# A decoder layer on one core: norms, gate and router of each token half take earlier places in every engine's order

## The edit

In every engine's list the layer norms, the gate, the logits and the choice of experts of a token half take earlier places. ScalarE issues the store of the router's weights itself. Raw weight tiles 2 and 3 are loaded into parts of `dt` and `dtu` that the scans of half 0 have finished with, and not into `prob`. The sync engine loads the spread weights of a step after the raw tiles of two steps ahead. The diff is cut to its core:

```diff
-        gu_raw = [wqk_raw[:, :], wv_raw[:, :], prob_flat[:, 0:CH], prob_flat[:, CH:2 * CH]]
+        gu_raw = [wqk_raw[:, :], wv_raw[:, :], dt[:, 0, 0:CH], dt[:, 1, 0:CH]]
...
 # sync engine
-            def store_weights(half):
...
+                    sp.wait_ge(da_done, STATES)
+                    sp.wait_ge(dbu_done, STATES)
+                    for n in (2, 3):
+                        load_gate_up(n)
+                        load_down(n)
...
-            for step in range(3, STEPS):
+            for step in range(4, STEPS):
                 for n in loads_of(step):
                     load_gate_up(n)
-                if step - 1 == HALF_STEPS:
-                    store_weights(1)
-                load_weights(step - 1)
+                load_weights(step - 2)
...
 # GpSimd, tail_head
                 elif a == 15:
                     past_turn_last()
                     split_down(0, True)
+                    split_gate_up(2, True)
+                    split_gate_up(3, True)
                 else:
                     past_turn(p, i)
+                    if a == 14:
+                        norm_scale(1, 0)
...
+            norm_scale(2, 1)
             sum_part(2 * STATES - 2)
-            pool.wait_ge(out_proj, NT)
...
 # ScalarE, pair_act
+                    if a == 15:
+                        copy_logits(0)
                     for b in range(BATCH):
                         hi(pT_hi[:, b, :], gb + pt + b, base + pt + b + 1, cols=3 * P)
...
+                    if a == 13:
+                        norm1_silu(0)
+                    elif a == 14:
+                        norm2(0)
                     if nxt:
                         exps(PRE_ATTN + PAIR_UNITS * p + HALF_UNITS * i + S_U)
+                        if a == 13:
+                            norm1_x1(0)
+                        elif a == 14:
+                            hi_x2(0)
                         normalise(2 * p + i + 1)
...
 # ScalarE, copy_groups
+                act.dma_start(w_blocks[0:HID // BLOCK, s].rearrange("(g k) t -> g k t", g=GROUPS),
+                              w_groups[:, s].unsqueeze(1).to_broadcast([GROUPS, EI // BLOCK, CH])).then_inc(w_stored, 16)
...
 # VectorE, pair_dve
                     if a == 14:
-                        gating(0)
-                    elif a == 15:
-                        lo_x2(0)
+                        stats(1, 0, turned)
...
+                    if a == 15:
+                        scan(1, j + 1)
+                        route_top(0)
+                        times_c(s + 1, j + 1, loads)
...
+                            if a == 14:
+                                lo_x2(0)
...
 # VectorE, after the heads
-            route_top(0)
-            for c in range(NC):
-                hidden(0, c, True)
             stats(0, 1, out_proj)
+            hidden(0, 0, True)
+            scan(0, 2 * STATES - 2)
+            hidden(0, 1, True)
+            times_c_of(2 * STATES - 2)
             scan(1, 2 * STATES - 1)
...
 # TensorE, pair_pe
-                    if tail and a == 15:
-                        turn_x2(0)
+                    if tail and a == 14:
+                        turn_y(0)
+                    elif tail and a == 15:
+                        logits(0)
                     for b in range(BATCH):
...
                         turn_probs(gb + pt + b, b)
+                    if tail and a == 15:
+                        turn_logits(0)
...
 # TensorE, after the heads
+            turn_weights(0)
             gate_up(0, 1)
             gate_up(1, 0)
-            turn_weights(0)
-            gate_up(1, 1)
             pe.wait_ge(groups_d, 1)
             open_acc(0, DK)
+            gate_up(1, 1)
             for step in range(2, FULL0):
                 down(step - 2)
-                if step == 5:
+                if step == 3:
+                    turn_y(1)
+                elif step == 4:
+                    logits(1)
+                elif step == 5:
+                    turn_weights(1)
+                gate_up(step, 0)
+                if step == 4:
                     turn_logits(1)
-                elif step == 7:
+                elif step == 6:
                     pe.wait_ge(groups_d, 2)
                     open_acc(DK, 2 * DK)
-                for c in range(NC):
-                    gate_up(step, c)
-                if step == 2:
-                    turn_y(1)
-                elif step == 3:
+                gate_up(step, 1)
+                if step == 3:
                     turn_x2(1)
-                elif step == 4:
-                    logits(1)
-                elif step == 6:
-                    turn_weights(1)
```

More of the change, by code:

```diff
@@ L200, in decoder_layer @@
         h_hi, h_lo = [q_hi, k_hi], [q_lo, k_lo]
-        prob_flat = prob[:, :, :].rearrange("p b s -> p (b s)")
-        gu_raw = [wqk_raw[:, :], wv_raw[:, :], prob_flat[:, 0:CH], prob_flat[:, CH:2 * CH]]
-        dn_raw = [wo_raw[:, :], inw[:, :], prob_flat[:, 2 * CH:2 * CH + D], prob_flat[:, 2 * CH + D:]]
+        gu_raw = [wqk_raw[:, :], wv_raw[:, :], dt[:, 0, 0:CH], dt[:, 1, 0:CH]]
+        dn_raw = [wo_raw[:, :], inw[:, :], dtu[:, 0, 0:D], dtu[:, 1, 0:D]]
         gu_hi, gu_lo = wqk_hi, wqk_lo
@@ L401, in _ @@
             load_down(0)
-            sp.wait_ge(filled, PRE_UNITS + PAIR_UNITS * (PAIRS - 1) + HALF_UNITS + BATCH)
-            for n in (2, 3):
+            for n in (4, 5, 6, 7):
                 load_gate_up(n)
+            for n in (4, 5):
                 load_down(n)
-            for n in (4, 5):
-                load_gate_up(n)
-            store_weights(0)
             for step in range(2):
                 load_weights(step)
-            for n in (4, 5):
+            for n in (6, 7):
                 load_down(n)
-            for step in range(3, STEPS):
+            for step in range(4, STEPS):
                 for n in loads_of(step):
                     load_gate_up(n)
-                if step - 1 == HALF_STEPS:
-                    store_weights(1)
-                load_weights(step - 1)
+                load_weights(step - 2)
                 for n in loads_of(step):
                     load_down(n)
-            load_weights(STEPS - 1)
+            for step in (STEPS - 2, STEPS - 1):
+                load_weights(step)
             for t in range(NT):
@@ L595, in tail_head @@
                     split_gate_up(1, True)
-                    norm_scale(1, 0)
                 sum_part(2 * a - 1)
@@ L603, in tail_head @@
                     split_down(1, True)
-                    split_gate_up(2, True)
-                    split_gate_up(3, True)
             def past_turn_last():
@@ L672, in _ @@
                 if step == 2:
-                    norm_scale(2, 1)
                     sum_part(2 * STATES - 1)
@@ L808, in pair_act @@
                     if a == 15:
-                        hi_x2(0)
+                        route_exps(0)
                     if nxt:
@@ L833, in pair_act @@
                         make_da(0, 0, 2, 2)
-                    if a == 14:
-                        norm2(0)
                 if not last:
@@ L844, in normed, with norm1_silu, norm1_x1 @@
                 act.activation(dst, src, func, scale=rstd[:, t:t + 1], bias=nbias[:, t:t + 1]).then_inc(done, 1)
-            def norm1(half):
+            def norm1_silu(half):
                 for t in range(4 * half, 4 * half + 4):
                     normed(2 * half, t, acc_t[:, t, :], silu_x1(t), ACT.Silu, silu_z)
+            def norm1_x1(half):
                 for t in range(4 * half, 4 * half + 4):
@@ L876, in copy_groups, with silu_gate @@
                    .then_inc(groups_d, 1)
-            def silu_gate(step, first=False):
-                for c in range(NC):
[L880 to L884, removed]
+                s = slice(half * CH, (half + 1) * CH)
+                act.wait_ge(groups_d, half + 1)
+                act.dma_start(w_blocks[0:HID // BLOCK, s].rearrange("(g k) t -> g k t", g=GROUPS),
+                              w_groups[:, s].unsqueeze(1).to_broadcast([GROUPS, EI // BLOCK, CH])).then_inc(w_stored, 16)
+                act.dma_start(w_blocks[HID // BLOCK:, s], w_groups[0:(HT * P - HID) // BLOCK, s]).then_inc(w_stored, 16)
+            def silu_gate(step, c, first=False):
+                s = slice(c * CH, (c + 1) * CH)
+                act.wait_ge(gate_f, NC * step + c + 1)
+                if not first:
+                    act.wait_ge(hid_d, NC * (step - 1) + c + 1)
+                act.activation(silu_g[:, s], bank(2 + 2 * c), ACT.Silu).then_inc(silu_d, 1)
             def hi_h(step, i):
@@ L911, in _ @@
                 pair_act(p, False, p == PAIRS - 1, True)
-                if p == 6:
-                    norm1(0)
-            copy_logits(0)
             make_da(1, 1, STATES - 1, 2 * STATES - 1)
-            route_exps(0)
-            silu_gate(0, True)
+            silu_gate(0, 0, True)
             copy_groups(0)
+            silu_gate(0, 1, True)
+            norm1_silu(1)
```

(55 more changed lines are left out.)

## The computation

```python
x = _layernorm(x + attention(x))                      # 16 heads of 128
y = mamba(ctx)                                        # 16 states, 256 channels, scan over 256 positions
x = _layernorm(x + swapaxes(y * silu(z=x), 1, 2))     # the gate
probs = softmax(x @ router_w.T)                       # 16 experts
vals, idx = top_k(probs, 4)                           # weights of the 4 best, not renormalised
moe = sum_e w[:, e] * ((silu(x @ gate_w[e].T) * (x @ up_w[e].T)) @ down_w[e].T)        # inner width 176
shared = sigmoid(x @ se_gate_w.T) * shared_mlp(x)     # inner width 704
x = _layernorm(x + moe + shared)
```

## Baseline

| what | value |
|---|---|
| median of three runs | 681.51 us (681.38 to 684.63) |
| profiled execution: its own time, its span | 683.63 us, 681.8 us |
| TensorE (PE) busy | 586.9 us, 86% of the span |
| VectorE (DVE) busy | 428.4 us, 63% |
| GpSimd (POOL) busy | 420.4 us, 62% |
| ScalarE (ACT) busy | 377.3 us, 55% |
| chain that ended last | PE 55%, DVE 18%, ACT 11%, issue 7%, DMA 6% |

### Profiler output for the unedited kernel

The page is one execution under the profiler, slowest core; times in us unless marked ns, Lnnn a source line. Parts: engine busy times, 40 slices in busy tenths (PEclk is TensorE's granted clock), DMA queues, the critical chain, the costliest instruction groups (busy, mean ns, idle before and its releaser), DMA issues.

```text
span 681.8 us, 10909 instructions
## 1 busy us (share of the span) xinstructions
PE 586.9 (86%) x3588; PEld 514.5 (75%) x3588; DVE 428.4 (63%) x829; ACT 377.3 (55%) x878; POOL 420.4 (62%) x360
## 2 busy tenths in 40 slices
PE   6789839999999897998978574799689999999995
PEld 3648738888888887888877563688578888888884
DVE  4647768989979698786876594554144444333334
ACT  5489645878777685676858553446164222222222
POOL 5805397737656569565451675488198666666662
PEclk9789788999999999999978798799979999999998
DMA  6042036555736645465363254741464444444421
GB/s 221 1 139 55 1 93 147 134 129 115 158 81 149 160 118 131 127 152 148 74 155 81 71 138 91 223 145 49 127 194 134 110 114 109 111 111 109 110 51 62
DMA packets 40003, 78.84 MB, mean 116 GB/s; under 512 B 4532, under 2 KB 13116, under 8 KB 39708
## 3 DMA queue, kind: packets, MB, share of 16 engines
q1 hardware_dynamic: 35356, 61.58, 31.9%
q0 software_dynamic: 4608, 16.78, 12.6%
HBM read 59.47 MB, written 2.10 MB: 90 GB/s over the span
## 4 chain that ended last, share of the span: by engine, by line
PE 55%; DVE 18%; ACT 11%; issue 7%; DMA 6%; POOL 2%; SPq 1%; POOLq 0%; ACTq 0%; DVEq 0%
PE ring L1291 13%; PE ring L1292 12%; PE ring L1293 12%; PE acc L1291 4%; PE acc L1292 4%; PE acc L1293 4%; DVE state L1034 4%; DVE stage L1042 3%; ACT prob L746 2%; ACT prob L744 2%; DMA y<-stage 2%; PE ring L1343 2%; DMA w_blocks<-w_groups 1%; ACT prob L737 1%; DVE dtu L960 1%
## 5 line engine op out<-in xcount | busy, mean ns | idle before, releaser
L1225 DVE TENSOR_TENSOR over_v_hi<-over_pT_hi,ring 128x512 f32<-128x512 f32 x56 | 38.4, 687 | 114.6 <-PE ring L1293 105.5
L1291 PE MATMUL ring<-xT_hi,wqk_hi 128*128 128x512 f32 x208 | 86.5, 416 | 26.4 <-DVE v_lo L980 19.7
L483 POOL TENSOR_TENSOR dbu<-dtu,bc 128x1024 f32<-128x1024 f32 x32 | 79.3, 2478 | 38.1 <-DVE state L1034 38.0
L1292 PE MATMUL ring<-xT_lo,wqk_hi 128*128 128x512 f32 x208 | 84.0, 404 | 0.0
L1293 PE MATMUL ring<-xT_hi,wqk_lo 128*128 128x512 f32 x208 | 83.5, 401 | 0.0
L1034 DVE TENSOR_TENSOR_SCAN state<-da,dbu 128x1024 f32<-128x1024 f32 x32 | 77.4, 2419 | 1.8 <-POOL dbu L483 1.8
L884 ACT ACTIVATE over_pT_hi<-ring 128x512 f32<-128x512 f32 x56 | 33.0, 597 | 80.1 <-PE ring L1293 80.0
L1291 PEld LDWEIGHTS ring<-xT_hi,wqk_hi 128*128 128x128 f32 x208 | 41.0, 197 | 38.9 <-DVE v_lo L980 14.8
L1233 DVE TENSOR_TENSOR over_v_hi<-over_v_hi,over_v_lo 128x512 f32<-128x512 f32 x56 | 54.5, 977 | 19.3 <-DMA over_v_lo<-w_blocks 16.0
L1291 PE MATMUL ring<-xT_hi,over_u 128*128 128x512 f32 x144 | 59.5, 413 | 7.4 <-DVE over_v_hi L1225 3.8
L642 POOL TENSOR_TENSOR q_lo<-over_v_hi,q_hi 128x512 fp32r<-128x512 f32 x28 | 35.9, 1289 | 43.7 <-ACT q_hi L891 42.5
(11 more groups left out here) (207 smaller groups left out, 1991.7 us busy)
## 6 DMA issues: line engine op xcount, KB each, us to landing
bc<-bc_dram SPq DMA_DIRECT2D x64, 256.0 KB, 4.6
y<-stage POOLq DMA_DIRECT2D x32, 512.0 KB, 7.0
over_v_lo<-w_blocks SPq DMA_DIRECT2D x16, 512.0 KB
over_v_lo<-w_blocks SPq DMA_DIRECT2D x24, 256.0 KB
wqk_raw<-in_wqk SPq DMA_DIRECT2D x18, 256.0 KB, 3.0
wv_raw<-in_wf SPq DMA_DIRECT2D x14, 256.0 KB, 2.6
wqk_raw<-in_wf SPq DMA_DIRECT2D x14, 256.0 KB, 2.6
prob<-in_wf SPq DMA_DIRECT2D x12, 256.0 KB, 3.2
```

The costliest lines, as they stand in the source:

```text
L483: pool.tensor_tensor(dbu[:, s % 2, :].rearrange("p (m t) -> p m t", t=CH), dtu[:, :, half * CH:(half + 1) * CH], b_all[:, s, :].unsqueeze( ...
L1225: dve.tensor_tensor(hid[:, s], silu_g[:, s], bank(3 + 2 * c), ALU.mult).then_inc(hid_d, 1)
L1291: pe.matmul(dst, lhs[0], rhs[0], start=start and n == 0, stop=False, skip_group_check=True)
L1292: pe.matmul(dst, lhs[0], rhs[1], start=False, stop=False, skip_group_check=True)
```

## Forecast, written ahead of the run

It took two TensorE waits for the weighted hidden tile, together 21.5 us, to follow from the router weights' store and read-back and set the end; 681.5 - 16 (first half) - 9.2 (second) + 3 (new waits) = about 659 us, range 650 to 671.

## On the chip

The edit saved 3.3% of the run time.

The changed kernel takes 660.58 us (median of 4, 659.89 to 661.98) against 683.07 us of the kernel before, run beside it. The ratio is 0.967, with a 95% interval from 0.963 to 0.971: 22.5 us less.

The account below looks back on a forecast made before the run.

Parts of the forecast that it names:

- First half: Before the first half's first down projection: 16 us less, as the store and read-back begin earlier behind more matmuls.
- The two short waits: TensorE's idle 4.69 us in 380 to 385, 2.52 in the next five, 3.80 in 405 to 410: perhaps halved.
- The turn of the weights: First half on TensorE: the router weights' turn goes ahead of three gate/up parts instead of one, within the 16 us.
- VectorE's last scans then bound it about as tightly as the weights do: At the first down projection, after 16 us less before it: VectorE's last scans limit its start about like the weights.
- Second half: TensorE's 9.2 us wait goes, with weights turned one and a half steps earlier and over 20 us of work behind.
- New waits of 3 us: Second half, added to the sum: 2 us waiting for VectorE's top-4 at the weights' turn, and some at half clock.
- The queues get nothing of their own: Store on ScalarE's queue and loads into dt and dtu: only keep queues from blocking, given no gain of their own.
- The rival: Heads 14 and 15: moved norms and logits make softmax, then splits, wait; all gain lost, 686 us; slower given 0.04.

## Review

### Why the prediction was nearly right, and where it missed

The kernel went from 683.07 to 660.58 us; 659 had been forecast. The main cause is that the router's weights, and the norms and logits ahead of them, are ready earlier, so that TensorE has other matmuls to do while the weights go to DRAM and come back. With the first half's order put back alone the kernel took 673.75 us (13.2 more), with the second half's 667.33 us (6.8 more), and with neither order but the new queues 679.77 us against 681.67 of the kernel before (1.9 less).

- **First half, forecast at 16 us: the mechanism was right, the term too large.** It measured 13.2 us by the run that put it back, and 11.8 us in the traces from a common point to the first down projection. The wait ahead of that projection fell from 12.3 to 5.8 us. The two short waits ahead of it, 7.2 us for the normed tokens and 3.8 us for the hidden units of step 0, were to shrink to about half. Their sum did, roughly (11.0 to 6.6 us), but not in that way: the first vanished, a wait of 1.5 us until the choice of experts is done is new, and the second grew to 5.1 us, as the hidden units now stand in VectorE's list behind a norm whose `rstd` GpSimd delivers late. A further 1.7 us, ahead of the scores of head 15, had no term.
- **The turn of the weights (their transpose on TensorE) ahead of three parts of gate and up instead of one: right, and the step that most of the first half hangs on.** With that turn alone put back, the kernel took 670.04 us, 9.5 us more. TensorE then waited 14.2 us for the first down projection.
- **"VectorE's last scans then bound it about as tightly as the weights do": in part.** In the changed kernel VectorE takes up the weights without waiting for their transfer, and they have time to spare: with the turn put back late, the way from it to the down projection took 18.0 us, and counted from the early turn at 392.33 us that would end at 410.4, some 5 us ahead of the down projection at 415.63 (an estimate). The list that ended last was GpSimd's, which the prediction did not name: it stood 5.29 us for VectorE's product and then had splits and an addition ahead of the low part. With two of its additions moved back the median fell by 2.5 us, the wait to 4.5 us, and VectorE's last product and copy ended last.
- **Second half, the 9.2 us wait ahead of its first down projection goes: right.** With only the new queues a wait of 6.7 us stays: the earlier turn removes that, the queues the other 2.5.
- **New waits of 3 us: about right.** They are 1.3 us ahead of the turn of the gated tokens and 1.1 us ahead of the turn of the router's weights, where 2 us had been estimated for the latter, and some at a lower clock.
- **The queues get nothing of their own: wrong.** They are worth about 2 us (1.9 by the medians, 2.3 in the traces). In the kernel before, raw-tile loads were issued after the store of the router's weights had landed and after the spread weights; the last of them landed at 494.58 us, 6.27 us long, and the chain from the turn to the down projection was 18.6 us. With the old order of the second half and the raw tiles ahead of the weights it is 16.3 us. By these chains the gain lies in what a queue's list waits on, not in the transfer: the store takes 4.92 us issued by the sync engine and 4.93 us issued by ScalarE.

The Trainium skill, in "Trainium Kernel Development and Optimization", section "Key Constraints", states that transfers issued from the sync, scalar and GpSimd queues run on the same 16 DMA engines, and that issuing from several only saves the sequencer's issue time. The store's 4.92 and 4.93 us agree as to the transfer; that the raw tiles no longer stand behind it saved more than the issue time (0.8 us) here.

The total came out close in part by luck, as the misses in size nearly cancelled: 2.8 us too much for the first half, against 1.9 us for the queues and 0.6 us for the second half (6.8 against 9.2 - 3). The rival, that the norms ahead of the exponentials would hold up the softmax and the splits and give back all of the gain, came only in small. The SiLUs fit between two waits of ScalarE, and the exponentials followed VectorE's masks; what it cost TensorE is 1.7 us ahead of the scores of head 15, where VectorE's low parts now stand behind the statistics of the moved norm, and 0.5 us for the low parts of that head's turned probabilities.

### What to carry to other kernels

A round trip through DRAM (here store, read-back and the steps around them, 16 to 19 us from the turn to its use) is not shortened by starting it early, but hidden: count the matmuls that stand between its start and its use, and move its start ahead of as many as are free. Once it is hidden, the next list in line binds (here GpSimd's splits and additions, then VectorE's products), so forecast the gain down to that one, not down to zero. In the kernel before, a store at the head of the sync engine's list that waited for its weights held the raw-tile loads behind it; look for such a place before giving a queue's reorder no value.

### What the runs showed of the hardware

Table loads of ScalarE: with the SiLU between two exponential stretches there are two loads, and in the changed kernel both lie in its idle time. The timeline of ScalarE after:

```profile
338.51 0.60 ACT L700 ACTIVATE z_hi<-ring 128x512 fp32r<-128x512 f32 x1 [0.40 <-PE ring L1304]
339.13 1.28 ACT L845 ACT_TABLE_LOAD   x1
340.44 1.93 ACT L845 ACTIVATE x_res<-acc,nbias,rstd 128x256 f32<-128x256 f32 x4
342.39 1.28 ACT L728 ACT_TABLE_LOAD   x1
```

Each takes 1.28 us and follows the activation before it within 0.03 us, so a switch costs 1.3 us here.

In "ScalarE: Activation LUTs", section "What ACT_TABLE_LOAD costs", the Trainium skill gives 1283 ns for the load and a drain of about 1380 ns more per switch. The trace agrees on the load, and shows no gap for the drain on either side of the first (0.02 us before it, 0.03 behind it); here the measurement decides.

VectorE and GpSimd slowed each other: with GpSimd's additions moved, the product of 1.24 us took 2.14 us beside GpSimd's subtractions, and one of those 2.25 instead of 1.26.

The Trainium skill, in "SBUF — State Buffer", section "SBUF: two separate sides", states that a VectorE operation with two SBUF inputs and a GpSimd operation that reads SBUF exclude each other for a whole instruction. The trace agrees: the product ends 1.1 us after the first subtraction (408.87 and 409.96 us), and the second subtraction 1.1 us after the product (411.08), each close to the 1.24 and 1.26 us that they take in the changed kernel.

Behind the 5.1 us wait of the first half TensorE ran slowly for a while. The granted clock of the changed kernel was 0.50, the 1.2 GHz level, from the end of that wait to 406.11 us, and 0.93, mostly the 2.4 GHz level, in the next 3.5 us:

```profile
400.82:406.11 5.29, 5.29 (x13) 3.80 (x13) 5.29 (x4) 4.65 (x10) 0.85 (x2) 0.50 0.62 182
406.11:409.63 3.52, 3.52 (x21) 2.84 (x20) 3.48 (x4) 0.60 (x1) 3.35 (x5) 0.93 0.94 225
```

So this wait cost more than its length. From the first down projection to the end the kernel gave back 7.8 us in the traces for 6.8 us less of waiting (9.2 to 1.3 + 1.1); the rest is TensorE's busy time there, 233.79 us before and 232.71 after.
